# Two skip sums as a product with ones over two rounded parts, and the next group's tokens split earlier, in a decoder-layer kernel

## The chip, the cores and the metric

The kernel runs on one core of one Trainium2 chip. The metric is the device time of one execution in microseconds (us), lower is better. Three runs of the kernel before gave 540.54, 540.75 and 542.11 us; their median is 540.75 us.

## The reference, cut to what matters

One decoder layer on 16 sequences of 128 tokens and 256 features, three sublayers, each followed by a layer norm: attention with gated queries and keys, a gated long convolution, and a feed-forward net (FFN) with 4-bit weights. The change touches the skip term of the second sublayer and the input of the first one:

```python
kv = vr[:, :, :, None, :] * x2r[:, :, None, :, :]            # v_i * ctx_j inside each of 16 heads of 8 channels
y = irfft(rfft(kv) * k_f)[..., :L]                           # one filter per head
skip = bias.reshape(H, num_heads)[None, :, :, None, None]    # one factor per channel i ... 
y = y + kv * skip                                            # ... of the head
out = einsum('bhijl,bhil->bhjl', y, x1r)                     # x1 and x2 are both ctx
```

In the reference the "channels" of this sublayer are the 128 tokens and its "length" the 256 features. So the skip term, for one token j, is ctx_j times the sum over the 8 tokens i of its head of skip_i * x_i * ctx_i.

## The kernel before

The 16 sequences run in four groups of four (T = 512 tokens, G = 4, g = 0 to 3). For each group the *network* is all that stands ahead of the FFN: projections (`proj`, 8 of them, and `vproj`), attention, layer norm, convolution, second norm. The FFN of a group has 16 steps (`n`); in step n TensorE (PE) multiplies `gate`, `up`, and, one step late, `down`.

The network of group g runs inside the FFN of group g-1. The function `schedule` writes this order out for each engine: a FFN has 16 *slots*, and the table `slots` says which stages of the next group's network go with each (attention in slots 0 to 5, `factor` in 7, `outproj` in 8, `norm` and `x1T` in 9, the 16 convolution stages `conv` in 10 to 15). A slot is gate, up, down, and the stages of the slot are put behind these three parts by `stages`. Between two FFNs stands a `turn(done, prev, g)`: the last `down` of group `done`, the end of the network of group `prev` (skip sums, transposing back, second norm), and the projections of group `g`. Nothing is scheduled by a tool: every engine runs its list in order, and semaphores hold it (`count(engine, semaphore, per group, g, k)`).

Counting from 0: the network of g = 1 runs in the FFN of g = 0, from about 103 us to the turn at about 210 us; that of g = 2 in the FFN of g = 1, to the turn at about 334 us; that of g = 3 in the FFN of g = 2. In the network of g = 1 VectorE (DVE) and ScalarE (ACT) have more to do than in the others: they still unpack the 4-bit FFN weights (`unpack`, L774 to L792 on DVE, L590 on ACT), one piece in each of slots 1 to 5 and 7 to 10 (`SECOND`).

The names that the change touches:

- **Float32r and split products.** A float32 product costs PE more than one pass; a product of tensors rounded to `float32r` takes one. The projections and the FFN use pairs: `split_mm` adds hi*lo, lo*hi and hi*hi (L1157 to L1159). The pairs are made by ACT, which rounds (`..._hi`), and by DVE, which subtracts what was rounded (`..._lo`).
- **Tokens.** `split_x(g)` makes such a pair of the tokens `xT_sb` (two tiles of 128x512): two copies on ACT (L564), two subtractions on DVE (L739). For g = 1 it runs in the network of g = 0, for g = 2 and 3 in the turn: on ACT first of all, on DVE behind the last convolution sum (`conv_sum`, L905 and L910) and ahead of `total`, which adds up the finished group's FFN output.
- **Skip sums.** GpSimd (POOL) multiplies `prod_sb` = x * ctx (L501, two halves j = 0 and 1, behind its `conv` stages 12 and 14). PE multiplies each half by `skip_mat`, a 128x128 block matrix of the skip factors in float32 (`skip`, L1339). DVE multiplies the sums by ctx (`gated_skip`, L920). `prod_sb` is the memory of `kT_sb`.
- **Behind the skip sums on PE** in a turn: `conv_back` (8 transposes, L1351), which waits until DVE has the last convolution sum (`conv_ready` 16), then `proj` 0 to 7.
- **Where a pair of rows meets its reader in the FFN:** `split` on DVE makes `inter_lo` (L1088) of step n at the end of slot n, and PE's `down` of step n waits for it in slot n+1.

Of the kernel before, what the change touches and what calls it, by code (L numbers as in the profile page):

```python
# [20 lines left out]
P = 128  # L21
# [10 lines left out]
QC = 256  # L32
# [21 lines left out]
def decoder_layer(nc, x, xT, ctx, ctxT, wq, wk, wvT, woT, fT, bias, skip, toep,  # L54
# [7 lines left out]
    with ExitStack() as stack:  # L62
# [17 lines left out]
        head_one = sb("head_one", [P, HT, DK])  # L80
        skip_mat = sb("skip_mat", [P, CH, CI])
        head_sel = sb("head_sel", [P, HT])
        half_sel = sb("half_sel", [P, 2])
# [7 lines left out]
        with ExitStack() as early:  # L91
            def sbe(name, shape, dt=F32):
                return early.enter_context(nc.sbuf_tensor(name, shape, dt))
            wv_sb = sbe("wv_sb", [P, KT, D])
            xT_sb = sbe("xT_sb", [P, KT, T])
            inter = sbe("inter", [P, 2, T])
        wv_lo = sb("wv_lo", [P, KT, D], F32R)
        xT_lo = sb("xT_lo", [P, KT, T], F32R)
        inter_lo = sb("inter_lo", [P, 2, T], F32R)

        xT_hi = sb("xT_hi", [P, KT, T], F32R)
# [8 lines left out]
        rms_sb = x1T_sb = qT_sb  # L110
        kT_sb = sb("kT_sb", [P, KT, T])
        fac_sb = prod_sb = kT_sb
# [73 lines left out]

        last_mm, last_stored = sems("last_mm", "last_stored")
        end_inter, end_hi, end_lo = sems("end_inter", "end_hi", "end_lo")
        (skip_added,) = sems("skip_added")
# [6 lines left out]
        code_f16 = code[:].bitcast(F16)[:, :, 1::2]  # L196
        weight = sb("weight", [P, 2, 2, QC])
        x2T_hi = sb("x2T_hi", [P, 2, T], F32R)
# [100 lines left out]
        def ahead(g):  # L299

            return g == 1
# [257 lines left out]
        def _(act):  # L559
# [14 lines left out]
            for i in range(4):  # L574
                if i == 2:
# [3 lines left out]
                    .then_inc(foldhi_ready, 1)  # L579
            act.wait_ge(filled, 6)  # L580
            act.wait_ge(bd_ready, 1)
            act.wait_ge(const_ready, 4)
# [65 lines left out]
            def factor(g, _):  # L648
                count(act, rT_mm, 2, g, 2)
                for mt in range(KT):  # L650
                    nc.scalar.activation(by_seq(fac_sb, mt), factor_part(mt), ACT.Copy).then_inc(rT_ready, 1)

            def x1T(g, _):
# [11 lines left out]
            def conv(g, h):  # L665

                if h + NTOEP - 1 < CH:
                    load_filter(g, h + NTOEP - 1)

            def norm(g, _):  # L670
# [12 lines left out]
            def turn(done, prev, g, beside=nothing):  # L683
                if g is not None and ahead(g):
                    proj(g, 0)
                    proj(g, 2)
                    round_x2(prev)
                    proj(g, 4)
                    proj(g, 6)
                    spread(g, 0)  # L690
                    return
                if g is not None:
                    if g:
                        split_x(g)
                    for p in range(0, 8, 2):
                        proj(g, p)
                        beside(p // 2)
                        if g == 0 and p == 2:
                            act.wait_ge(ld_wv, 16)
                            nc.scalar.activation(wv_hi[:], wv_sb[:], ACT.Copy).then_inc(wvhi_ready, 1)  # L700
                    spread(g, 0)
                    vproj(g, 0)
                    if g == 0:
                        spread(g, 1)
                if prev is not None:
                    round_x2(prev)
                if g is not None:
                    vproj(g, 1)
# [26 lines left out]
        def _(dve):  # L735
# [16 lines left out]
            for i in range(4):  # L752
                if i == 2:
# [7 lines left out]
                    .then_inc(foldlo_ready, 1)  # L761
            dve.wait_ge(const_ready, 4)
            nc.vector.tensor_scalar(skip_mat[:], skip_mat[:], skip_sb[:, 0:1], None, ALU.mult).then_inc(dve_const, 1)
            dve.wait_ge(dve_const, 7)
# [54 lines left out]
            def squares(g, mt):  # L819

                if mt == KT - 1 and ahead(g + 1):
                    split_x(g + 1)

# [66 lines left out]
            def conv(g, h):  # L890

                if h:
                    conv_sum(g, h - 1)
                if g == 0 and h == CH - 1:
                    gated_skip(g, 0)
# [93 lines left out]
            def turn(done, prev, g, beside=nothing):  # L989
# [6 lines left out]
                if prev is not None:  # L996
                    conv_sum(prev, CH - 1)
                if g is not None:
                    if not isinstance(g, int) or g:
                        split_x(g)  # L1000
                if done is not None:
# [99 lines left out]
            def finish():  # L1101
# [17 lines left out]
                for b in range(NB):  # L1119
# [3 lines left out]

            schedule(dve, turn, {"score": score, "squares": squares, "rms": rms, "factor": factor, "outproj": outproj, "norm": norm,
                                 "conv": conv, "join": join, "norm2": norm2, "late": late}, nothing, inner, split, unpack, finish)
# [3 lines left out]
        def _(pe):  # L1129
# [202 lines left out]
            def skip(g, j):  # L1332
# [4 lines left out]
                    elif g == 0 and j:  # L1337
                        pe.wait_ge(z_ready, CH - 1)
                    nc.tensor.matmul(skip_bank(g, j)[:, :], skip_mat[:].rearrange("p h i -> p (h i)"), prod_sb[:, j, :],  # L1339
                                     start=True, stop=True).then_inc(skip_mm, 1)  # L1340
# [170 lines left out]
```

## Time and profile before

| | us |
|---|---|
| three runs, median (range) | 540.75 (540.54 to 542.11) |
| the profiled execution, whole | 540.84 |
| its span, first to last instruction | 539.0 |
| PE busy | 521.3 |
| DVE busy | 369.4 |
| ACT busy | 153.2 |
| POOL busy | 125.6 |

The span and every time in the rows are those of one profiled execution, in us from its first instruction. What lies around the span is 540.84 - 539.0 = 1.84 us. PE's matmuls overlap in the rows: one starts before the other has come out, so what a stretch costs is read from starts, not from lengths. A float32 matmul has two records (the projections' float32r ones have one).

### The profile page before, as it was taken

The page shows a single profiled execution, that of the slowest core. Times are in us where ns is not written, and L with a number is a line of the kernel's source. Part 1 is how long each engine was busy: PE and PEld are TensorE (multiplying, and loading weights), DVE is VectorE, ACT ScalarE, POOL GpSimd, SP SyncE. Part 2 cuts the span into 40 slices and gives each one's busy share as a digit, 9 for nine tenths or more (in the row PEclk, how much of TensorE's full clock was granted, in tenths as well). Part 3 has the DMA queues.
Part 4 walks back from the last instruction along what each step waited for, and adds up shares of the span by engine and source line. Part 5 has one row for each costly group of instructions (what it writes and reads, how often), then busy time and mean ns, then how long its engine had stood idle before and what let it go on. Part 6 is the DMA issues. An engine that isn't in the chain of part 4 may idle for free.

```text
span 539.0 us, 8767 instructions
## 1 busy us (share of the span) xinstructions
PE 521.3 (97%) x3335; PEld 424.2 (79%) x3335; DVE 369.4 (69%) x774; ACT 153.2 (28%) x277; POOL 125.6 (23%) x194
## 2 busy tenths in 40 slices
PE   8999899899999999999999999999999999999994
PEld 8746676667888888867888888866888888888883
DVE  5998989878595678865454768875464777743335
ACT  4564300333422112331333111241332101333230
POOL 3000198210014452220004444120013570100001
PEclk9999999999999999999999999999999999999998
DMA  5662321401111110050001110040001210010001
GB/s 158 170 184 79 88 78 52 136 21 49 51 29 29 52 49 1 0 193 5 1 1 49 50 50 11 1 152 6 1 1 49 69 40 1 2 39 1 1 0 39
DMA packets 25256, 26.80 MB, mean 50 GB/s; under 512 B 2816, under 2 KB 22784, under 8 KB 25216
## 3 DMA queue, kind: packets, MB, share of 16 engines
q1 hardware_dynamic: 14752, 16.26, 9.8%
q10 hardware_dynamic: 10032, 8.43, 5.4%
q0 software_dynamic: 432, 1.57, 0.8%
q8 instruction: 26, 0.43, 0.3%
q14 instruction: 14, 0.11, 0.1%
HBM read 24.15 MB, written 2.10 MB: 49 GB/s over the span
## 4 chain that ended last, share of the span: by engine, by line
PE 84%; DVE 9%; issue 3%; DMA 1%; POOL 1%; ACT 1%; POOLq 0%; DVEq 0%; SPq 0%; ACTq 0%
PE bank L1157 17%; PE bank L1158 16%; PE bank L1159 16%; PE front_bank L1320 5%; PE front_bank L1323 5%; PE front_bank L1321 5%; PE front_bank L1228 3%; PE front_bank L1214 3%; PE front_bank L1157 2%; PE front_bank L1159 2%; PE front_bank L1158 2%; PE front_bank L1290 2%; DMA raw_s<-in_up_s 1%; PE front_bank L1263 1%; DVE st L864 1%
## 5 line engine op out<-in xcount | busy, mean ns | idle before, releaser
L1157 PE MATMUL bank<-x2T_lo,ffn_hi 128*128 128x512 f32 x256 | 109.7, 429 | 1.4 <-DVE x2T_lo L1043 1.4
L1158 PE MATMUL bank<-x2T_hi,ffn_lo 128*128 128x512 f32 x256 | 100.7, 393 | 0.0
L1159 PE MATMUL bank<-x2T_hi,ffn_hi 128*128 128x512 f32 x256 | 100.7, 393 | 0.0
L1099 DVE TENSOR_TENSOR inter<-bank,inter 128x512 f32<-128x512 f32 x63 | 43.5, 691 | 82.6 <-PE bank L1159 82.4
L533 POOL TENSOR_TENSOR qbd<-qT_sb,ctxT_sb 128x256 f32<-128x256 f32 x128 | 79.4, 643 | 67.5 <-PE front_bank L1323 54.0
L474 POOL TENSOR_TENSOR ve<-ve,minus_half 128x2 f32<-128x2 f32 x24 | 18.4, 766 | 306.9 <-DVE ve L869 248.5
L727 ACT ACTIVATE inter_hi<-inter 128x512 fp32r<-128x512 f32 x63 | 39.8, 632 | 145.5 <-DVE inter L1099 145.5
L1157 PE MATMUL bank<-ffn_lo,inter_hi 128*128 128x256 f32 x256 | 76.3, 298 | 1.2 <-DVE inter_lo L1088 0.9
L714 ACT ACTIVATE inter<-bank 128x512 f32<-128x512 f32 x64 | 38.2, 597 | 128.5 <-PE bank L1159 128.5
L1158 PE MATMUL bank<-ffn_hi,inter_lo 128*128 128x256 f32 x256 | 71.6, 280 | 0.0
L1159 PE MATMUL bank<-ffn_hi,inter_hi 128*128 128x256 f32 x256 | 71.1, 278 | 0.0
L1088 DVE TENSOR_TENSOR inter_lo<-inter,inter_hi 128x512 fp32r<-128x512 f32 x63 | 47.4, 753 | 23.2 <-ACT inter_hi L727 17.5
L1157 PEld LDWEIGHTS bank<-x2T_lo,ffn_hi 128*128 128x128 f32 x256 | 48.1, 188 | 15.6 <-issue 8.0
L1159 PEld LDWEIGHTS bank<-x2T_hi,ffn_hi 128*128 128x128 f32 x256 | 48.1, 188 | 11.1
L1158 PEld LDWEIGHTS bank<-x2T_hi,ffn_lo 128*128 128x128 f32 x256 | 48.3, 189 | 7.8 <-issue 0.2
L814 DVE TENSOR_TENSOR gate_q<-front_bank,causal 128x1024 f32<-128x1024 f32 x32 | 39.1, 1222 | 20.7 <-PE front_bank L1228 20.7
L1157 PEld LDWEIGHTS bank<-ffn_lo,inter_hi 128*128 128x128 f32 x256 | 48.2, 188 | 6.4 <-issue 4.2
L905 DVE TENSOR_TENSOR qbd<-front_bank,ctxT_sb 128x256 f32<-128x256 f32 x128 | 47.8, 415 | 3.7 <-PE front_bank L1323 3.3
L1158 PEld LDWEIGHTS bank<-ffn_hi,inter_lo 128*128 128x128 f32 x256 | 48.1, 188 | 1.8
L1159 PEld LDWEIGHTS bank<-ffn_hi,inter_hi 128*128 128x128 f32 x256 | 48.0, 188 | 0.0
L910 DVE TENSOR_REDUCE gate_q<-qbd 128x64 f32<-128x512 f32 x64 | 43.9, 686 | 2.2
L1320 PE MATMUL front_bank<-qbd,toep_sb 128*128 128x256 f32 x128 | 39.1, 387 | 2.6 <-POOL qbd L533 1.9
(145 smaller groups left out, 775.0 us busy)
## 6 DMA issues: line engine op xcount, KB each, us to landing
toep_sb<-in_toep ACTq DMA_DIRECT2D x64, 128.0 KB, 2.1
xT_sb<-in_xT SPq DMA_DIRECT2D x4, 512.0 KB, 5.5
ctxT_sb<-in_ctxT SPq DMA_DIRECT2D x4, 512.0 KB, 4.8
x_sb<-in_x SPq DMA_DIRECT2D x4, 512.0 KB, 6.0
ctx_sb<-in_ctx SPq DMA_DIRECT2D x4, 512.0 KB, 6.9
out<-ctxT_sb POOLq DMA_DIRECT2D x3, 512.0 KB, 3.4
raw_w<-in_gate_p SPq DMA_DIRECT2D x8, 128.0 KB
raw_s<-in_gate_s SPq DMA_DIRECT2D x8, 128.0 KB
```

Source lines behind the costliest of these rows:

```text
L533: nc.gpsimd.tensor_tensor(pairs(kv_sb, h % 2)[:, kt], v_i, c_j, ALU.mult).then_inc(kv_ready, 1)
L714: nc.scalar.activation(inter[:, n % 2, :], gate_ps[:, :], ACT.Gelu_apprx_tanh).then_inc(gelu_ready, 1)
L727: nc.scalar.activation(inter_hi[:, n % 2, :], inter[:, n % 2, :], ACT.Copy).then_inc(ihi_ready, 1)
L814: nc.vector.tensor_tensor(sc_sb.rearrange("p (r k) c -> p r k c", k=2), front_ps[:, :, 0:2 * P].rearrange("p r (k c) -> p r k c", c=P), ca ...
L905: last = nc.vector.tensor_tensor(pairs(z_sb, h % 2)[:, lt], fb[h % 2][:, :].rearrange("p (k b j i) -> p k b j i", k=KT, b=NB, i=CI)[:, lt] ...
L910: nc.vector.tensor_reduce(conv_sb[:, :, :, h * CI:(h + 1) * CI], pairs(z_sb, h % 2), AX.X, ALU.add)\
L1088: nc.vector.tensor_tensor(inter_lo[:, n % 2, :], inter[:, n % 2, :], inter_hi[:, n % 2, :].bitcast(F32), ALU.subtract).then_inc(ilo_ready, 1)
L1099: nc.vector.tensor_tensor(inter[:, n % 2, :], up_ps[:, :], inter[:, n % 2, :], ALU.mult).then_inc(inter_ready, 1)
L1157: nc.tensor.matmul(ps, w_hi, x_lo, start=start, stop=False, skip_group_check=True)
L1158: nc.tensor.matmul(ps, w_lo, x_hi, start=False, stop=False, skip_group_check=True)
L1159: return nc.tensor.matmul(ps, w_hi, x_hi, start=False, stop=stop, skip_group_check=True)
L1320: nc.tensor.matmul(fb[h % 2][:, 0:n], diag, kv[:, 0:n], start=True, stop=True)
```

## The change

In the networks of g = 1 and g = 2 (`0 < g < G - 1`):

- ACT rounds prod * skip_i of a half into `prod_hi` in its stages `conv` 13 and 15; DVE makes `prod_lo` = prod * skip_i - prod_hi in its stages `conv` 13 and 15, there behind `conv_sum` 12 and 14. PE multiplies both by `skip_ones`, a block matrix of ones in float32r: two matmuls for each half in place of one in float32. g = 0 and g = 3 keep the old form.
- `split_x(g + 1)` goes out of the turn: ACT runs it in stage `factor` (slot 7), DVE behind the second half of `outproj` (slot 8).
- Once, at the start: ACT copies the mask into `skip_ones`, and DVE waits for that before it multiplies the skip factors into `skip_mat`.
- `kT_sb` and `weight` change their places in memory, so that `prod_lo` and `prod_hi` take the same bytes. ACT waits, ahead of the first `prod_hi`, until the last weight piece has been split (`wlo_ready`).

```diff
+            act.wait_ge(const_ready, 2)
+            nc.scalar.activation(skip_ones[:], skip_mat[:].rearrange("p h i -> p (h i)"), ACT.Copy)\
+                .then_inc(ones_rounded, 1)
...
             def factor(g, _):
                 count(act, rT_mm, 2, g, 2)
                 for mt in range(KT):
                     nc.scalar.activation(by_seq(fac_sb, mt), factor_part(mt), ACT.Copy).then_inc(rT_ready, 1)
+                if 0 < g < G - 1:
+                    split_x(g + 1)
...
+                if 0 < g < G - 1 and h in (CH - 3, CH - 1):
+                    j = h // 2 + 2 - CH // 2
+                    count(act, prod_ready, 2, g, j + 1)
+                    if j == 0:
+                        act.wait_ge(wlo_ready, NU - NU_S)
+                    nc.scalar.activation(prod_hi[:, j, :], prod_sb[:, j, :], ACT.Copy, scale=skip_sb[:, 0:1])\
+                        .then_inc(phi_ready, 1)
...
                 if g is not None:
-                    if g:
-                        split_x(g)
                     for p in range(0, 8, 2):
...
             dve.wait_ge(const_ready, 4)
+            dve.wait_ge(ones_rounded, 1)
...
+            def outproj_of(g, j):
+
+                outproj(g, j)
+                if j and 0 < g < G - 1:
+                    split_x(g + 1)
...
                 if h:
                     conv_sum(g, h - 1)
+                if 0 < g < G - 1 and h in (CH - 3, CH - 1):
+                    j = h // 2 + 2 - CH // 2
+                    count(dve, phi_ready, 2, g - 1, j + 1)
+                    nc.vector.scalar_tensor_tensor(prod_lo[:, j, :], prod_sb[:, j, :], skip_sb[:, 0:1],
+                                                   prod_hi[:, j, :].bitcast(F32), ALU.mult, ALU.subtract)\
+                        .then_inc(plo_ready, 1)
...
                 if prev is not None:
                     conv_sum(prev, CH - 1)
-                if g is not None:
-                    if not isinstance(g, int) or g:
-                        split_x(g)
                 if done is not None:
                     total(done)
...
+                    if 0 < g < G - 1:
+
+                        count(pe, plo_ready, 2, g - 1, j + 1)
+                        nc.tensor.matmul(skip_bank(g, j)[:, :], skip_ones[:], prod_hi[:, j, :], start=True, stop=False)
+                        nc.tensor.matmul(skip_bank(g, j)[:, :], skip_ones[:], prod_lo[:, j, :], start=False, stop=True)\
+                            .then_inc(skip_mm, 1)
+                        return
```

What stands in a row on the engines now is shown below, first of the kernel before, then of the changed one, whose line numbers are a little higher (an instruction is named by line, operation, output and inputs).

DVE in slot 8 of the network of g = 1, before: `inner`, the second half of `outproj` with its statistics, then `split`.

```order
L1099 TENSOR_TENSOR inter<-bank,inter 128x512
L883 TENSOR_TENSOR x_sb<-front_bank,x_sb 128x512
L864 BN_STATS st<-x_sb 128x6 x2
L867 BN_AGGR mv<-st 128x2 x2
L869 TENSOR_SCALAR ve<-mv 128x2
L1088 TENSOR_TENSOR inter_lo<-inter,inter_hi 128x512
L876 TENSOR_SCALAR x_sb<-x_sb,mv,ve 128x256 x4
```

The same place of the changed kernel.

```order
L1123 TENSOR_TENSOR inter<-bank,inter 128x512
L904 TENSOR_TENSOR x_sb<-front_bank,x_sb 128x512
L885 BN_STATS st<-x_sb 128x6 x2
L888 BN_AGGR mv<-st 128x2 x2
L890 TENSOR_SCALAR ve<-mv 128x2
L753 TENSOR_TENSOR xT_lo<-xT_sb,xT_hi 128x512 x2
L1112 TENSOR_TENSOR inter_lo<-inter,inter_hi 128x512
L897 TENSOR_SCALAR x_sb<-x_sb,mv,ve 128x256 x4
```

The two subtractions of the next tokens stand between the statistics and `inter_lo` now.

DVE from the end of slot 15 into the turn behind the network of g = 1, before: `conv_sum` 13, `split`, `conv_sum` 14 and 15, `split_x`, `total`.

```order
L905 TENSOR_TENSOR qbd<-front_bank,ctxT_sb 128x256 x2
L910 TENSOR_REDUCE gate_q<-qbd 128x8x8
L1088 TENSOR_TENSOR inter_lo<-inter,inter_hi 128x512
L905 TENSOR_TENSOR qbd<-front_bank,ctxT_sb 128x256 x2
L910 TENSOR_REDUCE gate_q<-qbd 128x8x8
L905 TENSOR_TENSOR qbd<-front_bank,ctxT_sb 128x256 x2
L910 TENSOR_REDUCE gate_q<-qbd 128x8x8
L739 TENSOR_TENSOR xT_lo<-xT_sb,xT_hi 128x512 x2
L984 TENSOR_TENSOR ctxT_sb<-bank,x_sb 128x512 x2
L920 TENSOR_TENSOR ctx_sb<-bank,ctx_sb 128x512
```

The same place of the changed kernel, from `conv_sum` 12 on.

```order
L932 TENSOR_TENSOR qbd<-front_bank,ctxT_sb 128x256 x2
L937 TENSOR_REDUCE gate_q<-qbd 128x8x8
L918 SCALAR_TENSOR_TENSOR prod_lo<-kT_sb,skip_sb,prod_hi 128x512
L1123 TENSOR_TENSOR inter<-bank,inter 128x512
L932 TENSOR_TENSOR qbd<-front_bank,ctxT_sb 128x256 x2
L937 TENSOR_REDUCE gate_q<-qbd 128x8x8
L1112 TENSOR_TENSOR inter_lo<-inter,inter_hi 128x512
L932 TENSOR_TENSOR qbd<-front_bank,ctxT_sb 128x256 x2
L937 TENSOR_REDUCE gate_q<-qbd 128x8x8
L918 SCALAR_TENSOR_TENSOR prod_lo<-kT_sb,skip_sb,prod_hi 128x512
L932 TENSOR_TENSOR qbd<-front_bank,ctxT_sb 128x256 x2
L937 TENSOR_REDUCE gate_q<-qbd 128x8x8
```

One `prod_lo` stands ahead of `inner` of slot 15, the other ahead of the last convolution sum; the two subtractions are gone from behind that sum.

## Rows read from the trace of the kernel before

**Rows 1.** The page: busy time by engine; the clock that TensorE was granted.

```profile
PE 521.3 (97%) x3335; PEld 424.2 (79%) x3335; DVE 369.4 (69%) x774; ACT 153.2 (28%) x277; POOL 125.6 (23%) x194
...
PEclk9999999999999999999999999999999999999998
```

**Rows 2.** Waits of PE, 100 to 215 us: waiter, releaser, total, times, longest.

```profile
PE bank L1157 <- DVE x2T_lo L1043: 1.4, 1, 1.4
...
PE front_bank L1228 <- DVE kT_sb L805: 0.2, 1, 0.2
```

**Rows 3.** Timeline of PE, turn at 210 us: start, length, instruction, count, [idle before].

```profile
210.36 1.88 PE L1339 MATMUL bank<-kT_sb,skip_mat 128*128 128x512 f32 x4
212.08 1.04 PE L1351 MATMUL front_bank<-ident,gate_q 128*128 128x128 f32 x8
212.87 0.48 PE L1157 MATMUL front_bank<-xT_lo,fold_hi 128*128 128x512 f32 x1
...
213.42 0.39 PE L1159 MATMUL front_bank<-xT_hi,fold_hi 128*128 128x512 f32 x1
...
223.92 0.39 PE L1159 MATMUL front_bank<-xT_hi,fold_hi 128*128 128x512 f32 x1
```

**Rows 4.** Timeline of DVE in the same turn.

```profile
209.14 0.76 DVE L905 TENSOR_TENSOR qbd<-front_bank,ctxT_sb 128x256 f32<-128x256 f32 x2
209.93 0.69 DVE L910 TENSOR_REDUCE gate_q<-qbd 128x64 f32<-128x512 f32 x1
210.53 1.28 DVE L739 TENSOR_TENSOR xT_lo<-xT_sb,xT_hi 128x512 fp32r<-128x512 f32 x2
211.73 1.28 DVE L984 TENSOR_TENSOR ctxT_sb<-bank,x_sb 128x512 f32<-128x512 f32 x2
```

**Rows 5.** Timelines of ACT, POOL and DVE in slot 15 ahead of it.

```profile
202.47 0.60 ACT L714 ACTIVATE inter<-bank 128x512 f32<-128x512 f32 x1 [4.01 <-PE bank L1159]
205.87 0.63 ACT L727 ACTIVATE inter_hi<-inter 128x512 fp32r<-128x512 f32 x1 [2.81 <-DVE inter L1099]
...
204.97 1.27 POOL L501 TENSOR_TENSOR kT_sb<-x_sb,ctx_sb 128x512 f32<-128x512 f32 x1
...
205.15 0.69 DVE L1099 TENSOR_TENSOR inter<-bank,inter 128x512 f32<-128x512 f32 x1 [2.19 <-PE bank L1159]
```

**Rows 6.** Groups of DVE's instructions by line: busy us, mean ns | idle before.

```profile
L792 DVE SCALAR_TENSOR_TENSOR weight<-code,raw_s 128x512 f32<-128x512 f16 x24 | 16.8, 701 | 3.2 <-PE bank L1254 0.5
```

**Rows 7.** Timelines of DVE and PE, first turn: the transposes wait for DVE.

```profile
93.12 0.69 DVE L910 TENSOR_REDUCE gate_q<-qbd 128x64 f32<-128x512 f32 x1
...
93.86 1.09 PE L1351 MATMUL front_bank<-ident,gate_q 128*128 128x128 f32 x8 [0.71 <-DVE gate_q L910]
94.71 0.48 PE L1157 MATMUL front_bank<-xT_lo,fold_hi 128*128 128x512 f32 x1
```

**Rows 8.** Timelines of DVE, PE and POOL, slots 8 and 9 of g = 1.

```profile
159.95 0.69 DVE L1088 TENSOR_TENSOR inter_lo<-inter,inter_hi 128x512 fp32r<-128x512 f32 x1
...
160.79 0.36 PE L1157 MATMUL bank<-ffn_lo,inter_hi 128*128 128x256 f32 x1 [0.75 <-DVE inter_lo L1088]
...
160.12 1.21 POOL L474 TENSOR_TENSOR ve<-ve,minus_half 128x2 f32<-128x2 f32 x1 [3.96 <-DVE ve L869]
```

**Rows 9.** Timelines of DVE and PE, the same place of g = 2.

```profile
282.72 0.69 DVE L1088 TENSOR_TENSOR inter_lo<-inter,inter_hi 128x512 fp32r<-128x512 f32 x1
...
284.85 0.28 PE L1157 MATMUL bank<-ffn_lo,inter_hi 128*128 128x256 f32 x1
```

**Rows 10.** Timelines of POOL and DVE, slot 8 of g = 1, first half.

```profile
155.46 0.69 POOL L474 TENSOR_TENSOR ve<-ve,minus_half 128x2 f32<-128x2 f32 x1 [40.48 <-DVE ve L869]
...
155.72 0.68 DVE L780 TENSOR_TENSOR ffn_lo<-weight,ffn_hi 128x512 fp32r<-128x512 f32 x1
```

**Rows 11.** Timeline of ACT, slot 7 of g = 1.

```profile
152.15 0.63 ACT L727 ACTIVATE inter_hi<-inter 128x512 fp32r<-128x512 f32 x1 [3.67 <-DVE inter L1099]
```

**Rows 12.** Timeline of ACT at the start: its first projection.

```profile
10.92 0.69 ACT L607 ACTIVATE gate_q<-front_bank,b_small 128x512 f32<-128x512 f32 x1 [0.75 <-PE front_bank L1159]
```

More of the change, by code:

```diff
@@ L81, in decoder_layer @@
         skip_mat = sb("skip_mat", [P, CH, CI])
+        skip_ones = sb("skip_ones", [P, P], F32R)
         head_sel = sb("head_sel", [P, HT])
@@ L96, in decoder_layer @@
             inter = sbe("inter", [P, 2, T])
+            kT_sb = sbe("kT_sb", [P, KT, T])
+            weight = sbe("weight", [P, 2, 2, QC])
         wv_lo = sb("wv_lo", [P, KT, D], F32R)
@@ L99, in decoder_layer @@
         inter_lo = sb("inter_lo", [P, 2, T], F32R)
+        prod_lo = sb("prod_lo", [P, 2, T], F32R)
+        prod_hi = sb("prod_hi", [P, 2, T], F32R)
         xT_hi = sb("xT_hi", [P, KT, T], F32R)
@@ L110, in decoder_layer @@
         rms_sb = x1T_sb = qT_sb
-        kT_sb = sb("kT_sb", [P, KT, T])
         fac_sb = prod_sb = kT_sb
@@ L187, in decoder_layer @@
         last_mm, last_stored = sems("last_mm", "last_stored")
+        ones_rounded, phi_ready, plo_ready = sems("ones_rounded", "phi_ready", "plo_ready")
         end_inter, end_hi, end_lo = sems("end_inter", "end_hi", "end_lo")
@@ L196, in decoder_layer @@
         code_f16 = code[:].bitcast(F16)[:, :, 1::2]
-        weight = sb("weight", [P, 2, 2, QC])
         x2T_hi = sb("x2T_hi", [P, 2, T], F32R)
@@ L1122, in finish @@
                                             ALU.subtract, ALU.mult).then_inc(res_ready, 1)
-            schedule(dve, turn, {"score": score, "squares": squares, "rms": rms, "factor": factor, "outproj": outproj, "norm": norm,
+            schedule(dve, turn, {"score": score, "squares": squares, "rms": rms, "factor": factor, "outproj": outproj_of, "norm": norm,
                                  "conv": conv, "join": join, "norm2": norm2, "late": late}, nothing, inner, split, unpack, finish)
```

## The prediction, made before the changed kernel ran

> **What bounds the kernel now.** First the page: PE is busy 521.3 of 539.0 us, no other engine over 69%, and the clock that PE was granted stays at its upper level in all but the last slice [rows 1]. So two things can change the time: work taken from or given to PE, and the few places where PE stands still. The waits of PE say where these are: between 100 and 215 us, that is from one turn to the next, the longest lasts 1.4 us, when the FFN of g = 0 begins and x2T_lo is late [rows 2], and the next one is 0.75 us in slot 9 of the network of g = 1, for inter_lo [rows 8]. In the turn at 210 us PE works without a gap: skip sums, transposes, projections [rows 3]. The reader is to hold on to this: in the turn PE is the bound, in slot 8 of g = 1 DVE is.
>
> **The skip sums on PE.** Two float32 matmuls of 512 columns, four records, from 210.36 to 212.08, where the first transpose starts: 1.72 us, 0.86 us each [rows 3]. Their successors are four float32r matmuls of 512 columns with a weight load each. The projections are just that: from the start at 213.42 to that at 223.92 lie 45 such steps [rows 3], 10.50 / 45 = 0.233 us. Four take 0.93 us, so 1.72 - 0.93 = **0.79 us less in each of two turns**, as far as PE alone decides.
>
> **Does the next work follow so early?** The transposes wait for the last convolution sum on DVE. It ends at 209.93 + 0.69 = 210.62 [rows 4], and now the second prod_lo stands ahead of it. The trace has no such instruction with these operands; nearest is L792, of the same kind with 0.70 us [rows 6]. DVE's instructions follow each other a little faster than they are long: two L739 of 0.68 us from 210.53 to 211.73, 0.60 us a step [rows 4]. So prod_lo costs 0.60 to 0.70 us on DVE; I take 0.61, nearer to the step. The sum then ends at 211.23. In the first turn the transposes started 0.05 us behind it (93.12 + 0.69 = 93.81, start 93.86) [rows 7]: 211.28. PE is ready at 210.36 + 0.93 = 211.29. That is a dead heat. Where the transposes waited, the projections began 0.85 us behind them (94.71 - 93.86) [rows 7], where they did not, 0.79 us (212.87 - 212.08) [rows 3]; so up to 0.06 us may go. With a prod_lo of 0.70 us the transposes start at 211.37, and 0.71 - 0.06 = 0.65 us is left. The saving of a turn is 0.65 to 0.79 us; I take 0.72, **1.44 us for two**. Behind the transposes DVE is earlier than before: prod_lo (0.61) comes, two L739 (1.20) go [rows 4], so `total` starts 0.6 us earlier, and PE, 0.72 us earlier, keeps about the margin that it has there.
>
> **What feeds the new matmuls.** First half: DVE is done with the sum before at 205.15 - 2.19 = 202.96 and then waits for PE until 205.15 [rows 5]. ACT rounds behind its gelu, 202.47 + 0.60 + 0.63 = 203.70 (the rounding as long as L727) [rows 5]; prod_lo ends at 204.40, 0.75 us before DVE is wanted. Second half: POOL's product ends at 204.97 + 1.27 = 206.24, ACT's inter_hi at 206.50 [rows 5], so prod_hi is there at 207.13, and DVE asks for it at 209.14 [rows 4]. PE asks for the first half at 210.36 and for the second 0.47 us later, both long there. So these waits cost nothing; behind the waiting ACT stands only inter_hi of slot 15, which cannot start before 205.84 in any case.
>
> **The tokens out of the turn.** In the turn nothing waited for them: they were there at 211.73, PE wanted them at 212.87 [rows 3, 4]. So their going gives PE nothing beyond what is counted above. Their coming does cost. On ACT (slot 7) 1.2 us lie in front of an idle stretch of 3.67 us [rows 11]: nothing. On DVE (slot 8) two subtractions, 1.20 us [rows 4], come right ahead of inter_lo. In g = 1 this is the instruction for which PE stands still: inter_lo ends at 160.64, and down begins at 160.79, after 0.75 us of idling [rows 8]. The row of inter_lo has no idle time ahead of it: the unpacking of the weights has filled DVE, so there is no gap into which the subtractions could fall. So PE's wait grows by **1.20 us, once**. Nothing gives it back later: of the other waits of PE in this stretch the 1.4 us one lies ahead of it, at 103 us, and the third is 0.2 us [rows 2], and what DVE does after slot 8 is late by the same 1.2 us as PE itself. In g = 2 there is nothing to unpack, and inter_lo comes 1.4 us ahead of its reader: it ends at 282.72 + 0.69 = 283.41, now at 284.61; add the 0.15 us from its end to down, 284.76, against 284.85 when down starts [rows 8, 9]. It fits by 0.09 us: 0, at most some 0.1 us.
>
> **The start.** ACT has 0.75 us to spare ahead of its first projection [rows 12], into which a copy of 128x128 fits, so nothing; should DVE, which now waits for that copy, be held up, then once and by less than that idle time. The load of the tokens is not moved: SP issues it behind the turn before, as soon as the last `vproj` has read the old ones, some seven slots ahead of the new place.
>
> **The sum,** against the profiled execution: 540.84 + 1.20 + 0 - 1.44 = 540.60 us. The execution lies 0.09 us above the median of the runs (540.75), so 540.5 us. Its own ends, with 0.1 us either way for the slots: 540.84 + 1.1 - 1.58 = 540.36 and 540.84 + 1.3 - 1.30 = 540.84, less 0.09. A difference of 0.3% (1.6 us) is about what a measurement of this kernel can tell from none: the forecast is **no change that can be seen**, a gain of 1.4 us in the turns paid back in slot 8.
>
> **Rivals.** *The port that DVE and POOL share* makes slot 8 dearer. POOL's small L474 took 0.69 us in the first half of slot 8 [rows 10], but 1.21 us in the second, where it fell beside inter_lo [rows 8]: it stood until that ended (160.64 + 0.69 = 161.33 = 160.12 + 1.21). Now it will fall beside the first of two subtractions. If it then goes ahead of the second one and holds it up for its whole length, DVE loses up to 0.7 us more in g = 1, and in g = 2 0.7 - 0.1 = 0.6 us: 540.5 + 1.3 = 541.8 us, slower than before. It decides if DVE's second subtraction starts later than 0.6 us behind the first. Against it: L780, also with two inputs in SBUF, ran at its usual 0.68 us in the midst of L474 [rows 10]. The Trainium skill speaks for it ("SBUF — State Buffer", Who interferes with whom): a VectorE instruction with two SBUF inputs and a GpSimd instruction that reads SBUF exclude one another, and the later fully blocks for the whole instruction. By that rule the sum is 541.8 us, by the row of L780 540.5 us; the trace agrees for L474 and not for L780. 0.08.
>
> *The turns give less:* prod_lo runs longer than its kin, or the transposes start late; with 0.3 us a turn, 540.5 + 0.84 = 541.3 us. For it speaks the dead heat, against it that POOL rests there and nothing else would stretch DVE. 0.07.
>
> *Slot 8 costs nothing,* because the stall of rows 8 has another end than inter_lo, or DVE makes the time good: 540.75 - 1.44 = 539.3 us, with the full 0.79 us 539.2. Against it stands that inter_lo's end and down's start lie 0.15 us apart. 0.09, half of it beyond 0.3%.
>
> *The clock falls.* PE's stall in slot 9 becomes 0.75 + 1.20 = 1.95 us, longer than any in the rows; the 1.4 us one left the clock at its upper level [rows 1, 2]. If 1.95 us brings it to 1.2 GHz, every us of work then costs one more; from 2 us of such work on, the change is slower by over 0.3%, some 543 us with 2.5. No row shows such a fall ahead of the end. 0.06.
>
> **Chances.** Forecast 0.70; the others 0.08, 0.07, 0.09, 0.06. Faster by over 0.3%: half of the third rival, 0.05. Slower: the clock, and the port where it comes with a thin turn, 0.06 + 0.02 = 0.08. Within: 0.87. The range takes in the forecast, the thin turn and the port, with some run-to-run play below: 539.9 to 541.8 us.
>
> **What would show it.** Right: in both turns four matmuls 0.23 us apart where four stood 0.43 us apart, and the first transpose 0.65 to 0.79 us nearer to the first skip matmul; in slot 9 of g = 1 a wait of about 1.95 us for inter_lo, in that of g = 2 none to speak of; the two subtractions 0.60 us apart. Wrong: a wait of PE ahead of the skip sums; the second subtraction over 0.3 us late; a clock row below its level in mid-run; the wait in slot 9 unchanged.

## The result and the profile after

| | runs | median us (range) |
|---|---|---|
| kernel before | 22 | 541.55 (540.53 to 542.11) |
| changed kernel | 22 | 542.61 (540.39 to 544.29) |

The changed kernel takes 1.0020 times the time of the one before (95% interval 1.0012 to 1.0029): 0.2% slower. The forecast was 540.5 us, 0.25 us under the median of three runs (540.75) that was known then; 542.6 us lies outside its range, and on the other side. Of the 2.1 us between forecast and result 0.8 us are not the change's: over 22 runs the median of the kernel before itself is 541.55 us. The profiled execution took 542.74 us with a span of 540.9 us, against 540.84 and 539.0 us before.

Where the 1.9 us come in is read from PE's timeline, from the starts of the same instructions in the two kernels:

| place on PE | before | after | later by |
|---|---|---|---|
| first projection | 9.24 | 9.26 | 0.02 |
| matmuls `gate_q,v_sb` of the attention, g = 0 | 43.73 | 44.13 | 0.40 |
| FFN of g = 0 begins | 102.92 | 103.35 | 0.43 |
| `down` behind slot 8 of g = 1 | 160.79 | 162.43 | 1.64 |
| the next `gate` | 163.08 | 166.31 | 3.23 |
| skip sums, turn at 210 us | 210.36 | 213.56 | 3.20 |
| its projections | 212.87 | 215.36 | 2.49 |
| skip sums, next turn | 334.31 | 336.92 | 2.61 |
| its projections | 336.82 | 338.71 | 1.89 |
| end of the span | 539.0 | 540.9 | 1.9 |

So there are five steps: 0.4 us lost early, 1.2 us in slot 9 of g = 1, 1.6 us right behind it, and twice 0.7 us won in the turns; 0.1 us more is lost between the turns, in no single place. The page of the changed kernel first, its line of busy times and that of the granted clock, to be held against [rows 1]:

```profile
PE 521.7 (96%) x3335; PEld 425.6 (79%) x3335; DVE 371.9 (69%) x778; ACT 156.1 (29%) x282; POOL 125.8 (23%) x194
...
PEclk9999999999998999999999999999999999999999
```

The 13th slice (162 to 176 us) has fallen below the upper level; in the profile of the kernel before none in mid-run has.

**The turn at 210 us.** PE's timeline there (start, length, instruction, count) answers to [rows 3]:

```profile
213.56 0.39 PE L1366 MATMUL bank<-prod_hi,skip_ones 128*128 128x512 f32 x1
213.79 0.39 PE L1367 MATMUL bank<-prod_lo,skip_ones 128*128 128x512 f32 x1
214.01 0.40 PE L1366 MATMUL bank<-prod_hi,skip_ones 128*128 128x512 f32 x1
214.25 0.39 PE L1367 MATMUL bank<-prod_lo,skip_ones 128*128 128x512 f32 x1
214.51 1.10 PE L1382 MATMUL front_bank<-ident,gate_q 128*128 128x128 f32 x8
215.36 0.48 PE L1181 MATMUL front_bank<-xT_lo,fold_hi 128*128 128x512 f32 x1
```

Four matmuls 0.23 us apart stand where four records 0.43 us apart stood. From the first of them to the first projection pass 215.36 - 213.56 = 1.80 us, before 212.87 - 210.36 = 2.51 us. DVE's timeline in slot 15 and in the turn, as [rows 4, 5]:

```profile
206.91 0.75 DVE L918 SCALAR_TENSOR_TENSOR prod_lo<-kT_sb,skip_sb,prod_hi 128x512 fp32r<-128x512 f32 x1 [0.74 <-ACT prod_hi L683]
208.35 0.69 DVE L1123 TENSOR_TENSOR inter<-bank,inter 128x512 f32<-128x512 f32 x1 [0.69 <-PE bank L1183]
...
212.33 0.74 DVE L918 SCALAR_TENSOR_TENSOR prod_lo<-kT_sb,skip_sb,prod_hi 128x512 fp32r<-128x512 f32 x1
212.98 0.75 DVE L932 TENSOR_TENSOR qbd<-front_bank,ctxT_sb 128x256 f32<-128x256 f32 x2
213.77 0.69 DVE L937 TENSOR_REDUCE gate_q<-qbd 128x64 f32<-128x512 f32 x1
```

The second `prod_lo` delays the last convolution sum by 212.98 - 212.33 = 0.65 us; that sum ends at 214.46, and the transposes start 0.05 us behind it. The first `prod_lo` waits for ACT, but 0.69 us are left over before PE lets DVE go on.

**Slots 8 and 9 of g = 1.** Three timelines, of DVE, PE and POOL, answer to [rows 8]:

```profile
160.40 1.29 DVE L753 TENSOR_TENSOR xT_lo<-xT_sb,xT_hi 128x512 fp32r<-128x512 f32 x2
161.60 0.69 DVE L1112 TENSOR_TENSOR inter_lo<-inter,inter_hi 128x512 fp32r<-128x512 f32 x1
...
162.43 0.36 PE L1181 MATMUL bank<-ffn_lo,inter_hi 128*128 128x256 f32 x1 [1.94 <-DVE inter_lo L1112]
...
160.57 1.06 POOL L478 TENSOR_TENSOR ve<-ve,minus_half 128x2 f32<-128x2 f32 x1 [3.96 <-DVE ve L890]
```

PE's wait in the brackets grew from 0.75 to 1.94 us. What comes behind it is new. PE's timeline of the changed kernel, then the table of stretches (length, busy time of five engines with their counts, granted clock, DMA):

```profile
162.88 0.41 PE L1181 MATMUL bank<-ffn_lo,inter_hi 128*128 128x256 f32 x1
...
163.52 0.41 PE L1181 MATMUL bank<-ffn_lo,inter_hi 128*128 128x256 f32 x1
...
164.80 1.75 PE L1326 MATMUL front_bank<-ident,x_sb 128*128 128x128 f32 x8
166.31 0.48 PE L1181 MATMUL bank<-x2T_lo,ffn_hi 128*128 128x512 f32 x1
```

```profile
162.00:163.00 1.00, 0.57 (x4) 0.60 (x5) 1.00 (x4) 0.00 (x0) 0.00 (x0) 0.92 0.01 2
163.00:164.00 1.00, 1.00 (x7) 1.00 (x6) 1.00 (x3) 0.00 (x0) 0.00 (x0) 0.50 0.00 0
...
165.00:166.00 1.00, 1.00 (x7) 1.00 (x6) 0.52 (x1) 0.45 (x1) 0.00 (x0) 0.50 0.00 0
166.00:167.00 1.00, 1.00 (x7) 0.91 (x6) 0.78 (x2) 0.52 (x2) 0.00 (x0) 0.88 0.00 0
```

And the same two last steps of the kernel before, from its PE timeline:

```profile
162.29 1.04 PE L1302 MATMUL front_bank<-ident,x_sb 128*128 128x128 f32 x8
163.08 0.48 PE L1157 MATMUL bank<-x2T_lo,ffn_hi 128*128 128x512 f32 x1
```

The granted clock is 0.50, that is 1.2 instead of 2.4 GHz, from about 162.8 to 166.2 us. Three matmuls of `down` take 0.64 us there instead of 0.36, eight transposes 1.51 us to the next start instead of 0.79. From the start of `down` to the next `gate` it is 166.31 - 162.43 = 3.88 us, before 163.08 - 160.79 = 2.29: the fall costs 1.59 us in this execution.

**The same place of g = 2** has no wait, as [rows 9] had none (DVE, then PE):

```profile
286.46 0.68 DVE L1112 TENSOR_TENSOR inter_lo<-inter,inter_hi 128x512 fp32r<-128x512 f32 x1
...
287.39 0.28 PE L1181 MATMUL bank<-ffn_lo,inter_hi 128*128 128x256 f32 x1
```

**Early.** In the first network DVE waits longer for a weight piece. Its timeline, of the kernel before:

```profile
32.40 0.50 DVE L774 TENSOR_SCALAR code<-raw_w 128x256 int32<-128x256 int32 x2 [0.38 <-DMA raw_s<-in_up_s]
```

and of the changed one:

```profile
32.80 0.50 DVE L789 TENSOR_SCALAR code<-raw_w 128x256 int32<-128x256 int32 x2 [0.76 <-DMA raw_s<-in_up_s]
```

**The runs one by one.** Three of the 22 runs of the changed kernel took 540.39, 540.55 and 541.04 us, the forecast's time; the others lie from 541.77 to 544.29 us, and the six slowest of these have the lowest granted clock over the span, 0.989 to 0.991 (the three: 0.995 to 0.997). The kernel before has a lower clock in part of its runs too: of 24 that were timed beside the runs e5 to e7, 13 had 0.995 to 0.997 and took 540.26 to 541.23 us, 11 had 0.993 to 0.994 and took 541.33 to 542.27 us. As an estimate, 3.4 us at half clock, as behind slot 9, take 1.7 of some 541 us, or 0.003, off the mean clock; so the lower runs of the kernel before look like one such fall, and the six slowest of the changed kernel like more than one (of the other kernels only e3 has means as low, 0.990 and 0.991 in three of six runs). None of these runs was profiled, and the mean also holds the half clock at the end, so it is no sharp measure: three runs of the changed kernel have 0.995 and took 542.71 to 542.87 us.

### The profile page after: what moved, and what is told of

The parts are those of the page before. It is cut to its first block, busy times and chain, and to the rows that moved or that the text cites. A ratio compares the mean times of both kernels' runs of the same rounds, so it can differ in the third digit from the quotient of the medians.

```text
span 540.9 us, 8784 instructions
## 1 busy us (share of the span) xinstructions
PE 521.7 (96%) x3335; PEld 425.6 (79%) x3335; DVE 371.9 (69%) x778; ACT 156.1 (29%) x282; POOL 125.8 (23%) x194
## 4 chain that ended last, share of the span: by engine, by line
PE 84%; DVE 9%; issue 3%; DMA 1%; POOL 1%; ACT 1%; POOLq 0%; DVEq 0%; SPq 0%; ACTq 0%
PE bank L1181 17%; PE bank L1182 16%; PE bank L1183 16%; PE front_bank L1344 5%; PE front_bank L1347 5%; PE front_bank L1345 5%; PE front_bank L1252 3%; PE front_bank L1238 3%; PE front_bank L1181 2%; PE front_bank L1183 2%; PE front_bank L1182 2%; PE front_bank L1314 2%; DMA raw_s<-in_up_s 1%; PE front_bank L1287 1%; DVE st L885 1%
## 5 line engine op out<-in xcount | busy, mean ns | idle before, releaser
L478 POOL TENSOR_TENSOR ve<-ve,minus_half 128x2 f32<-128x2 f32 x24 | 18.1, 754 | 304.8 <-DVE ve L890 246.5
```

## The experiments

Each ratio is to runs of the kernel before that were timed beside it. The theory: DVE's two subtractions in slot 8 make PE stand for 1.94 us, and that brings the clock down in most runs. The rivals: the clock falls by itself and not for this stall; the tokens or the skip sums are dearer by themselves than counted; DVE has no room for the subtractions anywhere.

**e1: PE kept at work in the stall.** The changed kernel, with seven matmuls ahead of `down` in slot 9 of g = 1, whose results nobody uses.

```diff
+                if isinstance(g, int) and g == 0 and n == 8:
+                    pe.wait_ge(y_ready[0], 4)
+                    for _ in range(7):
+                        nc.tensor.matmul(fb[0][:, :], fold_hi[:, 0, 0, 0:P],
+                                         fold_hi[:, 0].rearrange("p k n -> p (k n)"),
+                                         start=True, stop=True, skip_group_check=True)
```

> The changed kernel, with 7 float32r matmuls of 512 columns (constants, into a bank that is free there) put on PE ahead of its wait for inter_lo in slot 9 of g = 1: 7 x 0.233 = 1.63 us of the 1.94 us for which PE stands still there. The wait for inter_lo itself stays, and its end does not move. Theory 'clock': the changed kernel loses its time because TensorE's clock falls to 1.2 GHz for a while behind this stall (granted clock 0.50 from 163 to 166 us in its profile); with PE busy the clock stays at 1.00 there, the loss of some 1.6 us goes, and the kernel stands 0.2 to 0.3 us under the kernel before (ratio 0.9995), with little scatter. Rival 'DVE': what is lost is the later inter_lo itself and what follows from it; then PE's filling changes nothing, and the ratio stays at 1.002.

Measured: 541.25 us, ratio 1.0010 (0.9996 to 1.0023). Two of its 11 runs took 543.52 and 544.05 us, so the scatter is not little, and the interval takes in the rival's 1.002; the time alone decides nothing here. `down` still starts when `inter_lo` is there, but PE idles for 0.31 us only (its timeline, then a stretch):

```profile
162.18 0.36 PE L1181 MATMUL bank<-ffn_lo,inter_hi 128*128 128x256 f32 x1 [0.31 <-DVE inter_lo L1112]
```

```profile
163.00:164.00 1.00, 1.00 (x11) 1.00 (x11) 1.00 (x4) 0.00 (x0) 0.00 (x0) 1.00 0.00 0
```

PE is no earlier for it, it only does not rest, and the clock stays up in the profile. 7 of 11 runs took 540.75 to 541.32 us at a clock of 0.996 to 0.997, where of the changed kernel's only 3 of 22 took less than 541.77 us.

**e7: half as much filling.** The same with three matmuls.

```diff
-                    for _ in range(7):
+                    for _ in range(3):
```

> The changed kernel with three instead of seven matmuls of 512 columns without a use in PE's stall in slot 9 of g = 1 (0.7 us), so that PE still stands idle for about 1.2 us there. Theory (it is the length of PE's idle stretch that brings the clock down, and 1.4 us of idling in the kernel before mostly left it up): no half clock behind slot 9, ratio about 1.000, as with seven. Rival (any stop of over 0.75 us at this place brings the clock down, or the fall is not the stall's): half clock from 163 to 166 us as in the changed kernel, ratio 1.002 to 1.003.

Measured: 541.51 us, ratio 1.0005 (0.9994 to 1.0016); 7 of 11 runs took 540.72 to 541.66 us at 0.996, four 541.77 to 542.17 at 0.993 to 0.994. PE stands for 1.23 us and the clock stays up in the profile:

```profile
162.94 0.36 PE L1181 MATMUL bank<-ffn_lo,inter_hi 128*128 128x256 f32 x1 [1.23 <-DVE inter_lo L1112]
```

```profile
163.00:164.00 1.00, 1.00 (x9) 1.00 (x10) 1.00 (x4) 0.00 (x0) 0.00 (x0) 1.00 0.00 0
```

The interval leaves out the rival's 1.002 to 1.003, which e1 had not done. So it is the long stop that matters, not that PE waits at this place.

**e3: the tokens alone.** The kernel before with `split_x(g + 1)` moved as in the change; the skip sums stay in float32.

```diff
+                if 0 < g < G - 1:
+                    split_x(g + 1)
...
-                    if g:
-                        split_x(g)
...
+            def outproj_of(g, j):
+
+                outproj(g, j)
+                if j and 0 < g < G - 1:
+                    split_x(g + 1)
...
-                if g is not None:
-                    if not isinstance(g, int) or g:
-                        split_x(g)
```

> The kernel before, with the split of the next tokens moved as in the changed kernel and nothing else; the skip sums stay in float32. Theory: the stall of 1.94 us in slot 9 of g = 1 and the fall of the clock come with this part alone, and no turn gives anything back: 1.2 us for the stall and in most runs 1.6 us for the clock, 2.5 to 3 us over the kernel before (ratio 1.005). Rival: the memory places or the skip sums have to do with it; then this kernel is 1.2 us slower at most (ratio 1.002).

Measured: 544.27 us, ratio 1.0061 (1.0041 to 1.0081). None of its six runs is below 542.94 us. PE's timeline and a stretch:

```profile
161.96 0.36 PE L1160 MATMUL bank<-ffn_lo,inter_hi 128*128 128x256 f32 x1 [1.94 <-DVE inter_lo L1091]
...
164.16 1.91 PE L1305 MATMUL front_bank<-ident,x_sb 128*128 128x128 f32 x8
```

```profile
163.00:164.00 1.00, 1.00 (x7) 1.00 (x5) 1.00 (x3) 0.00 (x0) 0.00 (x0) 0.50 0.00 0
```

The stall of 1.94 us and the half clock come with the tokens, without any of the new skip sums and with all tensors at their old places in memory. The time is as the theory had it, and the rival's 1.002 is left out.

**e4: the skip sums alone.** The changed kernel with `split_x(g)` back in the turn on ACT and DVE (the reverse of the diff of e3).

> The changed kernel with the split of the tokens back in the turn, so the skip sums by ones alone. The second prod_lo (0.65 us) now lies on DVE ahead of the convolution sum, split_x, total and all that DVE does in the turn. Theory: PE has its skip sums 0.72 us earlier, but DVE has proj's first q tile 0.65 us later than before, and PE, which needs it for its fourth projection and had 0.25 us to spare, waits there for about 1.1 us: each turn loses some 0.3 to 0.4 us, 0.7 us over the kernel before in all (ratio 1.001), and no fall of the clock. Rival, by my own prediction, which charged nothing to the tokens' place in the turn: the turns keep 0.72 us each, ratio 0.9973.

Measured: 543.2 us, ratio 1.0033 (1.0020 to 1.0046), so the loss is larger than the theory's 1.001. The clock did not fall in mid-run in its profile, but that is the quickest of the six runs (542.04 us, clock 0.998); the other five took 543.06 to 543.5 us at 0.992 to 0.995, and whether it fell in them is not known. The skip sums' 0.72 us are won, and lost again a little later in the same turn (timelines of PE and DVE):

```profile
217.75 0.50 PE L1178 MATMUL front_bank<-xT_lo,fold_hi 128*128 128x512 f32 x1 [0.99 <-DVE qT_sb L820]
...
216.95 0.75 DVE L820 SCALAR_TENSOR_TENSOR qT_sb<-front_bank,b_small,gate_q 128x512 f32<-128x512 f32 x1
```

DVE has `prod_lo` and the two subtractions in front of `total` now, reaches its part of the projections late, and PE's fourth projection waits 0.99 us for a bank, in both turns. Each half of the change alone costs more than both together.

**e2: the subtractions in slot 7.** The changed kernel; DVE splits the tokens at the head of `factor` (slot 7), and ACT, which has to round them first, behind `squares` in slot 4.

```diff
+                if mt == KT - 1 and 0 < g < G - 1:
+                    split_x(g + 1)
...
-                if 0 < g < G - 1:
-                    split_x(g + 1)
...
-            def outproj_of(g, j):
-
-                outproj(g, j)
-                if j and 0 < g < G - 1:
-                    split_x(g + 1)
...
+                if 0 < g < G - 1:
+                    split_x(g + 1)
```

> The changed kernel, but with the split of the next tokens at another place of the same network: ACT rounds behind its second half of squares (slot 4), DVE subtracts at the head of its stage factor (slot 7), where it stands idle for 2.75 us until ACT has the factors. Nothing is added ahead of inter_lo of slot 8 then. Theory 'clock and stall': PE's wait in slot 9 of g = 1 is back at 0.75 us, the clock stays up, and both turns keep their 0.72 us: 1.4 us under the kernel before, ratio 0.9973. Rival: the subtractions delay DVE wherever they stand, and the stall comes again (1.9 us in slot 9, ratio 1.002).

Measured: 542.58 us, ratio 1.0018 (1.0008 to 1.0028): both theory and rival missed, though the rival's ratio of 1.002 came true. The stall of slot 9 is back at 0.7 us, but a new one stands ahead of it (timelines of ACT and PE):

```profile
139.67 1.15 ACT L568 ACTIVATE xT_hi<-xT_sb 128x512 fp32r<-128x512 f32 x2 [3.12 <-DMA xT_sb<-in_xT]
...
148.68 0.98 PE L1298 MATMUL front_bank<-ident,qT_sb 128*128 128x128 f32 x7 [1.44 <-ACT qT_sb L653]
```

The next tokens reach the chip at 139.7 us only, and ACT, which does its list in order, held its gelu back until then; with that DVE and at last PE were late.

**e5: the subtractions in slot 12.** The changed kernel; ACT rounds in slot 7 as there, DVE subtracts in stage `conv` 4, behind `conv_sum` 3, where it idles.

```diff
-            def outproj_of(g, j):
-
-                outproj(g, j)
-                if j and 0 < g < G - 1:
-                    split_x(g + 1)
...
+                if 0 < g < G - 1 and h == 4:
+                    split_x(g + 1)
```

> The changed kernel, with DVE's two subtractions of the next tokens moved out of slot 8 to slot 12 (stage conv 4, behind conv_sum 3), where DVE idles for some 2 us; ACT's rounding stays where the changed kernel has it (slot 7). Theory (the stall in slot 9 of g = 1 and the clock behind it cost the gain, the tokens have to leave the turn): PE's wait for inter_lo in slot 9 of g = 1 is back at about 0.75 us, no half clock behind it, both turns keep 1.80 us from the first skip matmul to the first projection; 540.8 - 1.4 = 539.4 us in undisturbed runs, ratio about 0.997. Rival (DVE in the network of g = 1 has no room anywhere, the 1.2 us only show up at another wait): a new wait of PE of about 1 us in slots 12 to 15, ratio 1.000 or above. Second rival (tokens moved late, the projections of the turn wait for them): a wait of the first projection for xT_lo.

Measured: 540.12 us (539.09 to 540.99), ratio 0.9981 (0.9970 to 0.9992). Six of the 11 runs had a clock of 0.997 and took 539.09 to 540.12 us. Timelines of PE and DVE:

```profile
161.99 0.36 PE L1177 MATMUL bank<-ffn_lo,inter_hi 128*128 128x256 f32 x1 [0.74 <-DVE inter_lo L1108]
...
179.88 1.28 DVE L753 TENSOR_TENSOR xT_lo<-xT_sb,xT_hi 128x512 fp32r<-128x512 f32 x2
182.15 0.69 DVE L1119 TENSOR_TENSOR inter<-bank,inter 128x512 f32<-128x512 f32 x1 [0.99 <-PE bank L1179]
```

The stall is 0.74 us again, no half clock follows it, and DVE still waits 0.99 us for PE behind the subtractions. Both turns keep 1.79 us from the skip sums to the projections. The median stays above the 539.4 us that were expected, and the ratio of 0.997 lies at the end of the interval; some 0.4 us of the gap may be the early loss, which that sum had left out.

**e6 and e8: a weight piece later, too.** As e5, and the piece that DVE unpacks in slot 8 goes to slot 9, those behind it one slot on. The kernel was run in two sessions.

```diff
-        SECOND = [(0, 1, 0) if 1 <= s <= 10 and s != 6 else (0, 0, 0) for s in range(NT)]
+        SECOND = [(0, 1, 0) if 1 <= s <= 11 and s not in (6, 8) else (0, 0, 0) for s in range(NT)]
```

> As the run before it, and the weight piece that DVE unpacks in slot 8 of the network of g = 1 goes to slot 9, the later ones one slot on (the last in slot 11). Theory (PE's stall in slot 9 is DVE's queue in slot 8 and nothing else): the 0.75 us wait for inter_lo goes too, some 0.7 us less than the run before, 538.7 us in undisturbed runs, ratio about 0.996. Rival (the piece only moves the stall to slot 10): a wait of PE for inter_lo of 0.5 to 0.8 us one slot later, ratio that of the run before.

> The kernel of the run e6 once more, beside the one that follows, on the same chip. All profiles of kernels with the new skip sums show PE 0.3 to 0.4 us later at 44 us than the kernel before: 34.8 us from the first projection (9.3 us) to the first of the matmuls gate_q,v_sb there, against 34.49 us. Expected: 34.8 us again, DVE's wait for raw_s<-in_up_s 0.7 us, ratio 0.9966 as in e6.

Measured: ratio 0.9966 (0.9953 to 0.9979) with a median of 538.95 us in the first session, 0.9968 (0.9956 to 0.9980) with 539.03 us in the second. (One run of the first took 1308.54 us and is left out of both; with it the median is 539.3 us.) `down` follows `up` without a wait (e6):

```profile
161.18 0.40 PE L1179 MATMUL bank<-x2T_hi,ffn_hi 128*128 128x512 f32 x1
161.41 0.28 PE L1177 MATMUL bank<-ffn_lo,inter_hi 128*128 128x256 f32 x1
```

No other wait of PE took its place: between 100 and 215 us the 1.4 us for `x2T_lo` and 0.2 us are left. This kernel is about 0.3% faster than the kernel before, and so faster than the changed one too.

**e9: a fetch held back,** to find the cause of the early loss of 0.4 us. The kernel of e6; SP issues the fetch of the weight piece `in_down` later.

```diff
                 sp.wait_ge(deq_ready, u - NRAW + 1)
+                if u == 8:
+                    sp.wait_ge(s_mm, 2)
                 fetch(u)
```

> The kernel of e6, and SP holds back the fetch of the weight piece in_down (issued at 27.3 us in the changed kernel, 27.7 in the one before) until PE has done the second score matmul, some 0.5 to 0.7 us later. Theory (that fetch and the tokens behind it share the transfer engines with raw_s<-in_up_s, issued at 24.9 us, and make it land late, since SP got to them earlier): DVE's wait for raw_s<-in_up_s goes from 0.7 to 0.4 us or below, the stretch from the first projection to the matmuls gate_q,v_sb from 34.8 to 34.5 us, ratio 0.0006 below the run before. Rival (raw_s lands late for another reason): the wait and the stretch as in e6, or longer by what the held fetch itself is late.

Measured: ratio 0.9970 (0.9959 to 0.9981), no different from e8. DVE's timeline and SP's issue of e8:

```profile
32.80 0.49 DVE L789 TENSOR_SCALAR code<-raw_w 128x256 int32<-128x256 int32 x2 [0.84 <-DMA raw_s<-in_up_s]
...
27.24 0.34 SPq L414 DMA_DIRECT2D raw_w<-in_down_p  x1
```

and of e9:

```profile
33.03 0.50 DVE L791 TENSOR_SCALAR code<-raw_w 128x256 int32<-128x256 int32 x2 [0.64 <-DMA raw_s<-in_up_s]
...
28.43 0.34 SPq L414 DMA_DIRECT2D raw_w<-in_down_p  x1
```

The fetch went out 28.43 - 27.24 = 1.19 us later, 0.43 of it because the first projection is that much later in this execution (9.63 against 9.20 us), so 0.8 us by the hold; and DVE's wait fell by 0.2 us, not by 0.4. The stretch from the first projection to the matmuls `gate_q,v_sb` is 44.35 - 9.63 = 34.72 us, between e8 (34.92) and the kernel before (34.49). But kernels in which nothing is held back scatter as much: in e5 the wait is 0.55 us and the stretch 34.64 us, both below those of e9. So e9 shows no effect of the crowding of the transfers, and the cause stays open. What is shown is where the loss belongs: the wait is 0.38 us in the profiles of the kernel before and of e3, and 0.55 to 0.84 us in the nine profiles of kernels that have the new skip sums (stretch 34.64 to 34.92 us, against 34.49 and 34.48). These kernels have with them the copy of the mask at the start and the new places of `kT_sb` and `weight` in memory, and no run takes the three apart.

## Why the prediction was wrong, and what of it was right

**The step that failed** is the price of the stall in slot 9 of g = 1. Its length was forecast at 1.95 us and is 1.94 us; but it was charged with the idle time that it adds, 1.20 us, and nothing more. The rival that the clock falls had been seen, with about the right time (some 543 us), and was given a chance of 0.06. The runs show that it is the likelier case. Of eleven profiled executions (before, after, nine experiments) two have the stall of 1.94 us, the changed kernel and e3, and these two show the half clock right behind it; none of the other nine shows it there. With the stall filled in part (e1, e7), back at 0.7 us (e2, e4, e5) or gone (e6, e8, e9) it is not there. In the profiled execution it costs 1.59 us, and with it the sum comes out: 540.84 + 0.41 + 1.19 + 1.59 - 0.71 - 0.72 = 542.60 us (0.41 is the early loss, told below), against 542.74 measured. That the same fall lies behind each of the 19 slower runs of the changed kernel can't be seen, since only one of them was profiled; runs of the kernel before, which has no such stall, have low clocks too.

Two rows could have told more than was read from them. "The 1.4 us one left the clock at its upper level" [rows 1, 2] says nothing of a stall half a us longer, and the argument took it for evidence. And the three runs of the kernel before, 540.54, 540.75 and 542.11 us, already held one that was slower by 1.4 us, while the page of the clock shows a single execution of the quicker sort. The kernel of e6 and e8 is one and the same, and its clock fell at 51 us in the one profile and not in the other. By the Trainium skill, "TensorE: Matmul & The Clock Gate", Part 1: The HAM clock gate, the array's clock goes down when TensorE idles, and the moment at which it changes differs from run to run of one kernel. The profiles of e6 and e8 agree with the second part; with the first the stall of slot 9 agrees, and the fall at 51 us, with no idle time of note ahead of it, does not.

**A second term was mis-sized:** "the start" was taken at nothing, and 0.4 us are lost in the first network. The two waits that the prediction spoke of did cost nothing (PE's first projection is later by 0.02 us); the loss is at another place, DVE's wait for `raw_s` at 32 us, and its cause stays open (e9).

**Right were the other terms.** *Skip sums:* 0.71 us (2.51 - 1.80) in the first turn and 0.72 us (2.51 - 1.79) in the second, forecast 0.72. The dead heat came out as told: `prod_lo` takes 0.65 us of DVE, and the transposes start 0.05 us behind the last sum. *The feeds* cost nothing. *Slot 8:* 1.94 - 0.75 = 1.19 us, forecast 1.20. *g = 2:* no stall. *Out of the turn:* that DVE's margin in the turn rests on the two subtractions leaving is shown by e4, where PE waits 0.99 us without that.

That these terms come to about nothing is borne out by e7, where `down` waits for DVE as in the changed kernel but no fall of the clock follows in the profile: its ratio is 1.0005 (0.9994 to 1.0016), where the forecast was 540.5 / 540.75 = 0.9995. The three quickest runs of the changed kernel (540.39 to 541.04 us) hit the forecast's time, but as the best of 22, and with 0.4 us of early loss that the sum did not have: that is partly luck.

**The tokens' load** was put "some seven slots ahead" of its use. It is not: they land at 139.7 us (e2). In the changed kernel SP issues the load at 134.62 us and ACT rounds the tokens in slot 7, at 148.30 us, so it cost nothing; e2, which took the sentence at its word, paid for it.

**The rivals.** The port fell: the second subtraction is not held up (the two and `inter_lo` stand 1.20 us apart, twice 0.60), and POOL's L478, which began beside the first, took 1.06 us, after 1.21 us at this place before [rows 8]. That holds for this place only, and the row of L780 was a weak witness: in both kernels eight of DVE's 63 full `inter_lo` take 1.10 us in place of 0.69, each beside a product of POOL that began ahead of it. One of them, of the kernel before (timelines of POOL and DVE):

```profile
198.44 1.21 POOL L533 TENSOR_TENSOR qbd<-qT_sb,ctxT_sb 128x256 f32<-128x256 f32 x2 [1.47 <-PE front_bank L1323]
...
199.09 1.10 DVE L1088 TENSOR_TENSOR inter_lo<-inter,inter_hi 128x512 fp32r<-128x512 f32 x1
```

That "the turns give less" and that "slot 8 costs nothing" fell with the rows above.

## What to carry to other kernels

A stall of PE, the engine that bounds this kernel, can have two prices, the time it stands and the clock behind it; where an edit makes a stall longer than any in the trace, no row says that the clock will bear it, and that case deserves a large chance. Before work is moved out of a crowded place, look for a slot in which its engine waits for the bounding engine (here slot 12, 2 us of DVE's idling): the same two subtractions cost 1.2 us and the clock in slot 8, and nothing in slot 12. When an engine's stall at one place is its queue there (slot 8), the other work of that queue can be moved as well; that was worth as much as the skip sums of one turn. And where executions differ by more than the change is worth, here by some 1.4 us in the kernel before, neither three runs nor one profile are a baseline.

## What was not expected of the hardware

The clock fell after PE had started again: PE stopped at 162.43 - 1.94 = 160.49 us, began again at 162.43, and its matmuls slowed only from 162.9 on, though it was busy then without a gap.

A stall is not needed at all, and one of a given length does not always do it. In the profile of e5 the clock was at 0.50 behind a stall of 1.48 us in the first network, one that all these kernels have and that left it up in the others (PE's timeline, then a stretch):

```profile
68.56 0.67 PE L1340 MATMUL front_bank<-qbd,toep_sb 128*128 128x256 f32 x2 [1.48 <-POOL qbd L537]
...
70.55 1.06 PE L1340 MATMUL front_bank<-qbd,toep_sb 128*128 128x256 f32 x2
```

```profile
70.00:71.00 1.00, 1.00 (x4) 0.72 (x4) 0.21 (x1) 0.00 (x0) 0.77 (x3) 0.50 0.00 0
```

In those of e2, e6 and e9 it fell at 51 to 55 us, behind a run of small matmuls and no wait of note (a stretch of e6):

```profile
52.00:53.00 1.00, 1.00 (x4) 0.80 (x3) 0.86 (x5) 0.00 (x0) 0.00 (x0) 0.50 0.13 44
```

What a fall costs depends on what comes behind it. In e5 it costs 1.3 us: from the matmuls `gate_q,v_sb` to the FFN of g = 0 pass 60.54 us, 59.21 in e8. The falls at 51 us cost 0.45 us only, though about as long (from the first matmul of `proj` at 51.25 us to that of `vproj` at 64.11 pass 12.86 us in e6, 12.42 in e8): between them PE waits 1.48 us for DVE in e8 and 0.56 us in e6, so most of the loss goes into a wait that is there anyway. A fall like that of e5 would be of the size that parts the higher from the lower runs of the kernel before (some 1.4 us); as only one of its runs was profiled, one without a fall in mid-run, what parts them is not shown.
